# First projections in two passes over the contraction, with filler matmuls ahead of the attention units

## The chip, the cores and the metric

The kernel runs on all 8 cores of one Trainium2 chip. Each core computes its own 128 rows of the output, with no exchange between cores. The metric is the device time of the slowest core in microseconds; the time before is the median of 3 runs.

## What is computed

Two post-norm transformer layers on x of shape (4, 256, 512), all in fp32. The part that the change touches is the first layer's attention:

```python
q = (x @ Wq + bq).reshape(B, S, 32, 16).transpose(0, 2, 1, 3)
k = (x @ Wk + bk).reshape(B, S, 8, 16).transpose(0, 2, 1, 3)     # then repeated 4 times, v too
v = (x @ Wv + bv).reshape(B, S, 8, 16).transpose(0, 2, 1, 3)
scores = jnp.einsum('bhqd,bhkd->bhqk', q, k) / jnp.sqrt(16)
p = jax.nn.softmax(jnp.where(causal, scores, -1e9), axis=-1)
out = jnp.einsum('bhqk,bhkd->bhqd', p, v) ... @ Wo + bo
x = layernorm(x + out)
x = layernorm(x + x @ dequantized.T + bias)                      # then a second attention layer
x = layernorm(x + attention1(x)); x = layernorm(x + x @ ternary)
```

## The kernel before

Fp32 accuracy is kept by splitting each operand into a high part (a copy on ScalarE, in a reduced fp32 form) and a low part (what is left, on VectorE or GpSimd), and adding three products: high by high, low by high, high by low.

A core holds 256 rows of x (its own tile of 128, and the tile before it or a copy). The head of the program projects them to k, four groups of q (`q0` to `q3`) and v. Each is one 128-column tile of the weights `W0raw`, contracted over 512 in four chunks of 128 (`KC`): four matmuls of 128x256 for each of the three products, 12 in all, into one PSUM bank a tile (`A_BANK`). The tiles are taken one after the other. x comes in two halves of the contraction (`X_PARTS`), the weights tile by tile: tile 0 on ScalarE's DMA queue (followed by `first`, which holds the identity and the biases), x, tile 1, tiles 2 and 3, tiles 4 and 5 on SyncE's, then `tables` and `wo0`. ScalarE takes the high parts (L676 of x, L683 of the weights), VectorE the low parts of x (L818) and of tiles 0 and 1, GpSimd those of tiles 2 to 5 (L618). Ahead of the first projection TensorE runs 11 filler matmuls on zeros (`WARM`, L1093).

As each bank fills, ScalarE takes it with its bias (L688), VectorE takes the remainder (L833) and a second copy (L835, a CAST). After the last of q, `scores0(0)` may start (L1118), and SyncE begins the 24 small transfers that stack the heads (`stacked<-terms`, L588).

The attention of the first layer then runs as 16 units (`FIRST1`), n = 0 to 15. TensorE's order for a unit is: `unit_turn(n, 0)`, a transpose of four probability tiles (L391); `scores0(n + 3)` (L1121); the second `unit_turn`; and `values0(n - 1)` (L1135, L1137, L1142). A unit's probabilities come from its scores by a minimum on VectorE (L331), an exponential on ScalarE (L341), a reciprocal on VectorE (L348) and a multiplication on GpSimd (`unit_norm`, L358, 128x1024). `unit_turn` waits for that multiplication, and for the bank to be read by `part_lo` (L403). After unit 10, `project_out0` begins (L1157). The order on each engine is that of the code; queues run in order.

## Time and profile before

| | us |
|---|---|
| median of 3 runs (lowest and highest) | 204.51 (204.41 and 205.13) |
| the profiled execution's own time | 205.04 |
| its span, on the slowest core (core 0) | 203.2 |
| spans of the 8 cores | 198.0 to 203.2 |

| core 0 | busy us | share of the span |
|---|---|---|
| PE (TensorE matmul) | 184.6 | 91% |
| DVE (VectorE) | 156.6 | 77% |
| ACT (ScalarE) | 138.8 | 68% |
| POOL (GpSimd) | 105.3 | 52% |

The span runs from the first to the last instruction of a core; 1.84 us of the execution's own time lie around it. A busy TensorE isn't TensorE at its peak: the matmul times depend on the clock that it is granted, which the profile gives beside the busy times.

### The profile page before, as it was taken

What the parts mean: (1) busy time and instruction counts of PE and PEld (TensorE: products, weight loads), DVE (VectorE), ACT (ScalarE), POOL (GpSimd) and SP (SyncE); (2) the same over time, 40 slices, a digit from 0 to 9 for tenths busy, and PEclk for the clock granted to TensorE, in tenths of its full rate; (3) what the DMA queues carried; (4) which work ended last, traced back from release to release, by engine and by line L of the source; (5) the groups of instructions that cost most, each with busy time, mean ns of one, the idle gap of its engine ahead of it and who ended that gap; (6) DMA issues with size and microseconds to landing.
All of it is one profiled execution on the core that took longest, in us unless ns stands there. A gap on an engine that the chain in (4) does not pass through costs nothing. (4 is left out here: it accounts for less than half of the span.)

```text
span 203.2 us, 3250 instructions; the slowest of 8 cores (198.0 to 203.2 us)
## 1 busy us (share of the span) xinstructions
PE 184.6 (91%) x986; PEld 151.5 (75%) x986; DVE 156.6 (77%) x409; ACT 138.8 (68%) x367; POOL 105.3 (52%) x78
## 2 busy tenths in 40 slices
PE   7599799999999879699999899899999999997960
PEld 5499567787877658478789798788788878885840
DVE  0467775577878897976769966999998999897563
ACT  4374885699999866535485467997988798875200
POOL 8072476549737782463346032729585757636001
PEclk9979755599999999999999999999999999999997
DMA  6980799999960000627544650382958765000001
GB/s 152 249 296 16 88 227 206 199 284 295 313 218 2 3 3 0 205 87 202 203 166 185 213 205 0 73 332 61 313 177 287 213 203 181 27 2 0 5 0 52
DMA packets 5986, 30.19 MB, mean 149 GB/s; under 512 B 976, under 2 KB 1488, under 8 KB 3024
## 3 DMA queue, kind: packets, MB, share of 16 engines
q1 hardware_dynamic: 5536, 29.51, 48.6%
q10 hardware_dynamic: 432, 0.46, 0.8%
q8 instruction: 8, 0.13, 0.2%
q14 instruction: 10, 0.08, 0.1%
HBM read 27.74 MB, written 0.26 MB: 138 GB/s over the span
## 5 line engine op out<-in xcount | busy, mean ns | idle before, releaser
L358 POOL TENSOR_TENSOR scores_sb<-scores_sb,rowrec 128x1024 f32<-128x1024 f32 (+1 forms) x22 | 37.5, 1702 | 50.8 <-DVE rowrec L348 41.8
L341 ACT ACTIVATE scores_sb<-scores_sb,rowmin 128x256 f32<-128x256 f32 (+1 forms) x96 | 44.3, 464 | 8.3 <-DVE rowmin L331 7.6
L522 DVE TENSOR_TENSOR Wl<-raw,Wh 128x512 fp32r<-128x512 f32 x54 | 48.1, 920 | 0.0
L515 ACT ACTIVATE Wh<-raw 128x512 fp32r<-128x512 f32 x80 | 44.8, 627 | 1.9 <-PE bank L1157 1.7
L529 POOL TENSOR_TENSOR Wl<-raw,Wh 128x512 fp32r<-128x512 f32 x26 | 38.8, 1506 | 13.3 <-ACT Wh L515 13.3
L331 DVE CUSTOM_DVE_ANT_0 scores_sb<-bank,tables 128x256 f32<-128x256 f32 (+1 forms) x96 | 31.8, 374 | 12.9 <-issue 9.3
L399 ACT ACTIVATE PTh<-bank 128x512 fp32r<-128x512 f32 x40 | 22.9, 590 | 9.3 <-PE bank L391 9.2
L391 PE MATMUL bank<-first,scores_sb 128*128 128x128 f32 x160 | 26.1, 299 | 1.8 <-DVE scores_sb L364 1.2
L403 DVE TENSOR_TENSOR PTl<-bank,PTh 128x512 fp32r<-128x512 f32 x40 | 26.4, 677 | 0.5 <-ACT PTh L399 0.4
L391 PEld LDWEIGHTS bank<-first,scores_sb 128*128 128x128 f32 x160 | 20.2, 153 | 7.1 <-DVE scores_sb L364 1.9
L341 ACT ACTIVATION_READ_ACCUMULATOR scores_sb<-scores_sb,rowmin 128x1 f32 x96 | 18.2, 189 | 0.0
L435 POOL TENSOR_TENSOR rstd<-vareps,minus_half 128x1 f32<-128x1 f32 x5 | 3.7, 739 | 19.7 <-DVE vareps L1040 13.3
L1121 PE MATMUL bank<-stacked 48*128 48x256 f32 x56 | 12.2, 346 | 1.3 <-DMA stacked<-terms 1.2
L1050 PE MATMUL bank<-Wh,XTh 128*128 128x512 f32 x32 | 12.9, 404 | 0.0
L1051 PE MATMUL bank<-Wl,XTh 128*128 128x512 f32 x32 | 12.7, 396 | 0.0
L1052 PE MATMUL bank<-Wh,XTl 128*128 128x512 f32 x32 | 12.6, 394 | 0.0
L1121 PEld LDWEIGHTS bank<-stacked 48*128 48x128 f32 x56 | 9.0, 223 | 4.2 <-issue 2.3
L415 ACT ACTIVATE OTh<-bank 128x512 fp32r<-128x512 f32 x10 | 5.9, 594 | 9.0 <-PE bank L1302 8.2
L1135 PE MATMUL bank<-PTh,Vzh 128*128 128x512 f32 x24 | 11.7, 489 | 0.0
L1157 PE MATMUL bank<-Wh,OTh 128*128 128x512 f32 x40 | 11.6, 411 | 0.0
L1157 PE MATMUL bank<-Wl,OTh 128*128 128x512 f32 x40 | 11.1, 395 | 0.0
L1157 PE MATMUL bank<-Wh,OTl 128*128 128x512 f32 x40 | 11.0, 395 | 0.0
(131 smaller groups left out, 407.4 us busy)
## 6 DMA issues: line engine op xcount, KB each, us to landing
raw<-chunks_in SPq DMA_DIRECT2D x20, 1024.0 KB, 5.8
stacked<-terms SPq DMA_DIRECT2D x24, 80.0 KB, 3.7
W0raw<-w_in SPq DMA_DIRECT2D x2, 512.0 KB, 9.2
wo<-wo_in SPq DMA_DIRECT2D x1, 1024.0 KB, 12.7
qv<-q_vals_in SPq DMA_DIRECT2D x1, 1024.0 KB, 7.9
qs<-q_scales_in SPq DMA_DIRECT2D x1, 1024.0 KB, 10.6
scores_sb<-xt_in SPq DMA_DIRECT2D x2, 256.0 KB, 4.9
X<-x_in SPq DMA_DIRECT2D x1, 512.0 KB, 5.0
```

The source lines that it names most:

```text
L331: last = nc.vector.tensor_tensor_reduce(out=scores_sb[:, i, h, 0:w], in0=score_bank(n, half)[:, (h % 2) * S:(h % 2) * S + w], in1=table, s ...
L341: last = nc.scalar.activation(row, row, ACT.Exp, bias=rowmin[:, i, h:h + 1], scale=-1.0, accum_out=rowsum[:, i, h:h + 1])
L358: nc.gpsimd.tensor_tensor(view, view, scale, ALU.mult).then_inc(norm_done, 1)
L391: last = nc.tensor.transpose(turned_bank(p)[:, h * P:(h + 1) * P], scores_sb[:, n % SBUFS, h, part * P:(part + 1) * P], ident)
L399: nc.scalar.activation(PTh[:, p % PARTS, :], turned_bank(p)[:], ACT.Copy).then_inc(pt_hi, 1)
L403: nc.vector.tensor_tensor(PTl[:, p % PARTS, :], turned_bank(p)[:], PTh[:, p % PARTS, :].bitcast(F32), ALU.subtract).then_inc(pt_lo, 1)
L515: nc.scalar.activation(Wh[s][:, j, :], raw[(c - 2) % SLOTS][:, j, :], ACT.Copy).then_inc(w_hi, 1)
L522: nc.vector.tensor_tensor(Wl[s][:, j, :], raw[(c - 2) % SLOTS][:, j, :], Wh[s][:, j, :].bitcast(F32), ALU.subtract).then_inc(w_lo_dve, 1)
L529: nc.gpsimd.tensor_tensor(Wl[s][:, j, :], raw[(c - 2) % SLOTS][:, j, :], Wh[s][:, j, :].bitcast(F32), ALU.subtract).then_inc(w_lo_pool, 1)
L1050: nc.tensor.matmul(out_ap, lh, rh, start=start, stop=False)
L1121: last = nc.tensor.matmul(scores, stacked[rows, g // 2, h, t * P:(t + 1) * P], stacked[rows, g // 2, GRP, :], start=True, stop=True)
L1157: done = nc.tensor.matmul(out_ap, (xh, xh, xl)[kind][:, c, :], (wh, wl, wh)[kind][:, c, :], start=(first and i == 0), stop=(last and i == ...
```

## The change

The contraction of the first projections is cut in two halves. TensorE goes over all six tiles with the first half (6 matmuls a tile) and then over all six with the second half, so that six banks stay open between the passes; within a tile the order is high by high, high by low, low by high. The loads follow the same halves: x half 0, weights half 0 in three transfers, x half 1, weights half 1 in two. The splits are eight pieces instead of six: tiles 0 and 1 of each half alone (128x256), tiles 2, 3 and 4, 5 in pairs (128x512). VectorE takes pieces 0, 1, 2, 4 and 5, GpSimd pieces 3, 6 and 7. ScalarE splits all pieces before it takes the first bank. VectorE no longer waits for `first` ahead of its first splits. There are 13 fillers ahead of the projections instead of 11, and 23 new ones behind them: 4 before and 8 after `scores0(2)`, then 5, 4 and 2 within units 0, 1 and 2.

```diff
@@ -84,10 +84,14 @@
 LOADED = CHUNKS[2:]
 SLOTS = 4
 SPLIT_SLOT = [c if c < 4 else c % 2 if c < 8 else (c + 2) % 4 for c in range(len(CHUNKS))]
-WARM = 11
-W0_DVE = 2
-W0_LOADS = ((0,), (1,), (2, 3), (4, 5))
+WARM = 13
+WARM_RAMP = {"scores1": 4, "scores2": 8, 0: (3, 2), 1: (2, 2), 2: (1, 1)}
 X_PARTS = 2
+HC = KC // X_PARTS
+W0_LOADS = ((0, (0, 1)), (0, (2, 3)), (0, (4, 5)), (1, (0, 1)), (1, (2, 3, 4, 5)))
+W0_PIECES = ((0, (0,)), (0, (1,)), (0, (2, 3)), (0, (4, 5)), (1, (0,)), (1, (1,)), (1, (2, 3)), (1, (4, 5)))
+W0_DVE = (0, 1, 2, 4, 5)
+W0_POOL = (3, 6, 7)
 WF_AT = {8: 0, 9: 1, 10: 2, 11: 3}
 WF_HI_AT = {10: 0, 11: 1, 12: 2, 13: 3}
 SPLIT1 = 2
@@ -563,19 +567,27 @@
             order = [None] + CHUNKS[CHUNKS.index("Q3"):]
             return (order[2 * g:2 * g + 2] + [None, None])[:2]
...
         @block.sync
         def _(sp):
-            def load_w0(i):
-                tiles = slice(W0_LOADS[i][0], W0_LOADS[i][-1] + 1)
-                sp.dma_start(W0raw[:, tiles], w0_in[:, tiles]).then_inc(w0_loaded[i], 16)
-
-            for i in range(X_PARTS):
+            def load_x(i):
                 sp.dma_start(xt[:, xt_part(i)], xt_in[:, xt_part(i)]).then_inc(xt_loaded[i], 16)
-            load_w0(1)
-            load_w0(2)
-            load_w0(3)
+
+            load_x(0)
+            load_w0(sp, 1)
+            load_w0(sp, 2)
+            load_x(1)
+            load_w0(sp, 3)
+            load_w0(sp, 4)
             sp.dma_start(tables[:], tables_in).then_inc(tables_loaded, 16)
             sp.dma_start(wo0[:], wo0_in).then_inc(wo0_loaded, 16)
@@ -613,9 +625,10 @@
...
+            for i in W0_POOL:
+                hold(pool, w0_hi, i + 1)
+                part, tiles = w0_piece(i)
+                nc.gpsimd.tensor_tensor(W0l[:, part, tiles], W0raw[:, part, tiles], W0h[:, part, tiles].bitcast(F32),
                                         ALU.subtract).then_inc(w0_lo_pool, 1)
             unit_norm(pool, 0)
             wo0_split_lo(pool, 0)
@@ -675,32 +688,30 @@
...
-            act.dma_start(W0raw[:, 0:1], w0_in[:, 0:1]).then_inc(w0_loaded[0], 16)
+            load_w0(act, 0)
             act.dma_start(first[:], first_in).then_inc(first_loaded, 16)
             x_split(0)
-            w0_split(0)
+            for i in range(4):
+                w0_split(i)
             x_split(1)
-            w0_split(1)
-            w0_split(2)
-            w0_split(3)
+            for i in range(4, 8):
+                w0_split(i)
             act.wait_ge(bk_scaled, 1)
             q_or_k("k", GRP, bk_s[:])
             for i in range(GRP):
-                if i + 4 < 6:
-                    w0_split(i + 4)
                 q_or_k(f"q{i}", i, first[:, P + i:P + i + 1])
             wo0_split_hi(act, 0)
             wo0_split_hi(act, 1)
...
@@ -835,13 +847,15 @@
                 nc.vector.tensor_copy(terms[again][:, j, :], terms[0][:, j, :].bitcast(F32)).then_inc(hi_copied, 1)
             nc.vector.memset(OTh[:, 0].bitcast(F32), 0.0).then_inc(zeros_set, 1)
+            x_split(0)
+            w0_split(0)
+            w0_split(1)
+            w0_split(2)
             v.wait_ge(first_loaded, 16)
             nc.vector.tensor_scalar(bk_s[:], first[:, P + 4:P + 5], -SCALE0, None, ALU.mult).then_inc(bk_scaled, 1)
-            x_split(0)
-            w0_split(0)
             x_split(1)
-            for m in range(1, W0_DVE):
-                w0_split(m)
+            w0_split(4)
+            w0_split(5)
             def wf_split(i):
@@ -1051,42 +1065,33 @@
                 nc.tensor.matmul(out_ap, lh, rl, start=False, stop=False)
                 return nc.tensor.matmul(out_ap, ll, rh, start=False, stop=stop)
...
+            def project0(what, m, part):
+                bank = banks[A_BANK[a_use(what)]]
+                pe.wait_ge(x_hi, part + 1)
+                wait_w0_hi(part, m)
+                for c in range(HC):
+                    nc.tensor.matmul(bank[:, 0:S], W0h[:, part, m, c, :], XTh[:, part * HC + c, :],
+                                     start=(part == 0 and c == 0), stop=False)
+                pe.wait_ge(x_lo, part + 1)
+                for c in range(HC):
+                    nc.tensor.matmul(bank[:, 0:S], W0h[:, part, m, c, :], XTl[:, part * HC + c, :],
+                                     start=False, stop=False)
+                wait_w0_lo(part, m)
+                for c in range(HC):
+                    last = nc.tensor.matmul(bank[:, 0:S], W0l[:, part, m, c, :], XTh[:, part * HC + c, :],
+                                            start=False, stop=(part == X_PARTS - 1 and c == HC - 1))
+                if part == X_PARTS - 1:
+                    last.then_inc(a_full, 1)
             def warm_up(count):
                 for _ in range(count):
@@ -1094,10 +1099,11 @@
             pe.wait_ge(zeros_set, 1)
             warm_up(WARM)
-            project0("k", 0)
-            for i in range(GRP):
-                project0(f"q{i}", i + 1)
-            project0("v", GRP + 1)
+            for part in range(X_PARTS):
+                project0("k", 0, part)
+                for i in range(GRP):
+                    project0(f"q{i}", i + 1, part)
+                project0("v", GRP + 1, part)
             def scores0(n):
                 g, t = GROUPS[n % NKV], ORDER[n // NKV]
@@ -1195,11 +1201,17 @@
                                            ident)
             last.then_inc(a_full, 1)
             scores0(1)
+            warm_up(WARM_RAMP["scores1"])
             scores0(2)
+            warm_up(WARM_RAMP["scores2"])
             for n in range(FIRST1):
                 unit_turn(pe, n, 0)
+                if n in WARM_RAMP:
+                    warm_up(WARM_RAMP[n][0])
                 if n + 3 < FIRST1:
                     scores0(n + 3)
+                if n in WARM_RAMP:
+                    warm_up(WARM_RAMP[n][1])
                 for part in range(1, parts_before(n + 1) - parts_before(n)):
                     unit_turn(pe, n, part)
                 if n == T_X1:
```

On TensorE, at the start of the program. `bank2` takes k, `bank3` takes q0; `W0h` and `W0l` are the high and low parts of the weights, `XTh` and `XTl` those of x. Before:

```order
L1093 MATMUL bank7<-OTh 128x512 x11
L1067 MATMUL bank2<-XTh,W0h 128x256 x4
L1075 MATMUL bank2<-XTh,W0l 128x256 x4
L1081 MATMUL bank2<-XTl,W0h 128x256 x4
L1067 MATMUL bank3<-XTh,W0h 128x256 x4
L1075 MATMUL bank3<-XTh,W0l 128x256 x4
L1081 MATMUL bank3<-XTl,W0h 128x256 x4
```

Now, from q3 (`bank0`) and v (`bank6`) of the first pass into the second pass (`bank2`, which is k again); line numbers are those of the changed kernel:

```order
L1083 MATMUL bank0<-XTh,W0h 128x256 x2
L1087 MATMUL bank0<-XTl,W0h 128x256 x2
L1091 MATMUL bank0<-XTh,W0l 128x256 x2
L1083 MATMUL bank6<-XTh,W0h 128x256 x2
L1087 MATMUL bank6<-XTl,W0h 128x256 x2
L1091 MATMUL bank6<-XTh,W0l 128x256 x2
L1083 MATMUL bank2<-XTh,W0h 128x256 x2
L1087 MATMUL bank2<-XTl,W0h 128x256 x2
L1091 MATMUL bank2<-XTh,W0l 128x256 x2
```

The 72 matmuls are the same in number; each tile's 12 stand in two groups of 6, with the other five tiles between them, so that no bank is full before the second half of the data is there.

On TensorE, from the second `scores0` to the second unit. Before:

```order
L1118 MATMUL bank<-terms 128x256 x12
L1121 MATMUL bank<-stacked 128x256 x4
L391 MATMUL bank<-first,scores_sb 128x128 x4
L1121 MATMUL bank<-stacked 128x256 x4
L391 MATMUL bank<-first,scores_sb 128x128 x8
L1121 MATMUL bank<-stacked 128x256 x4
L391 MATMUL bank<-first,scores_sb 128x128 x4
```

Now:

```order
L1124 MATMUL bank<-terms 128x256 x12
L1098 MATMUL bank<-OTh 128x512 x4
L1127 MATMUL bank<-stacked 128x256 x4
L1098 MATMUL bank<-OTh 128x512 x8
L395 MATMUL bank<-first,scores_sb 128x128 x4
L1098 MATMUL bank<-OTh 128x512 x3
L1127 MATMUL bank<-stacked 128x256 x4
L1098 MATMUL bank<-OTh 128x512 x2
L395 MATMUL bank<-first,scores_sb 128x128 x8
L1098 MATMUL bank<-OTh 128x512 x2
L1127 MATMUL bank<-stacked 128x256 x4
L1098 MATMUL bank<-OTh 128x512 x2
```

The fillers (L1098) stand between the transposes (L395, before L391) and the scores (L1127, before L1121); nothing else changes place.

On ScalarE, at the start of the program. Before, and then now:

```order
L676 ACTIVATE XTh<-scores_sb 128x512
L683 ACTIVATE W0h<-W0raw 128x512 x3
L688 ACTIVATE terms<-bank,bk_s 128x256
L683 ACTIVATE W0h<-W0raw 128x512
L688 ACTIVATE terms<-bank,first 128x256
L683 ACTIVATE W0h<-W0raw 128x512
L688 ACTIVATE terms<-bank,first 128x256 x3
```

```order
L696 ACTIVATE W0h<-W0raw 128x256 x2
L696 ACTIVATE W0h<-W0raw 128x512 x2
L689 ACTIVATE XTh<-scores_sb 128x512
L696 ACTIVATE W0h<-W0raw 128x256 x2
L696 ACTIVATE W0h<-W0raw 128x512 x2
L701 ACTIVATE terms<-bank,bk_s 128x256
L701 ACTIVATE terms<-bank,first 128x256 x4
```

The five banks are taken in one row behind the last split, where before two splits stood between them.

## Rows read from the trace of the kernel before

**Rows 1.** The page's slices: granted TensorE clock, tenths of full speed

```profile
PEclk9979755599999999999999999999999999999997
```

**Rows 2.** Cores: span and mean granted clock

```profile
core 0: 203.2 us, clock 0.943
core 3: 198.0 us, clock 0.968
core 7: 202.8 us, clock 0.952
```

**Rows 3.** Timeline, TensorE, core 7: start us, us, engine, line, operation, count

```profile
20.26 0.64 PE L1075 MATMUL bank<-XTh,W0l 128*128 128x256 f32 x4
20.73 0.64 PE L1081 MATMUL bank<-XTl,W0h 128*128 128x256 f32 x4
21.30 1.68 PE L1118 MATMUL bank<-terms 16*128 16x256 f32 x12
25.49 0.74 PE L1121 MATMUL bank<-stacked 48*128 48x256 f32 x4 [0.53 <-DMA stacked<-terms]
27.60 1.11 PE L391 MATMUL bank<-first,scores_sb 128*128 128x128 f32 x4 [1.38 <-POOL scores_sb L358]
31.11 1.08 PE L391 MATMUL bank<-first,scores_sb 128*128 128x128 f32 x4 [0.20 <-DVE PTl L403]
36.68 0.60 PE L391 MATMUL bank<-first,scores_sb 128*128 128x128 f32 x4
37.21 0.73 PE L1121 MATMUL bank<-stacked 48*128 48x256 f32 x4
37.87 0.66 PE L391 MATMUL bank<-first,scores_sb 128*128 128x128 f32 x4
38.84 0.39 PE L1135 MATMUL bank<-PTh,Vzh 128*128 128x512 f32 x1
39.07 0.39 PE L1137 MATMUL bank<-PTh,Vzl 128*128 128x512 f32 x1
39.76 0.60 PE L391 MATMUL bank<-first,scores_sb 128*128 128x128 f32 x4
61.90 1.16 PE L1157 MATMUL bank<-Wh,OTh 128*128 128x512 f32 x4
```

**Rows 4.** Timeline, ScalarE, GpSimd and VectorE, core 7

```profile
11.97 1.15 ACT L683 ACTIVATE W0h<-W0raw 128x512 fp32r<-128x512 f32 x2 [0.92 <-DMA W0raw<-w_in]
12.74 5.11 POOL L618 TENSOR_TENSOR W0l<-W0raw,W0h 128x512 fp32r<-128x512 f32 x4 [8.00 <-ACT W0h L683]
13.38 0.62 ACT L683 ACTIVATE W0h<-W0raw 128x512 fp32r<-128x512 f32 x1
14.01 1.40 DVE L835 CAST terms<-terms 128x256 fp32r<-128x256 f32 x1
20.49 0.48 DVE L833 SCALAR_TENSOR_TENSOR terms<-bank,first,terms 128x256 fp32r<-128x256 f32 x1 [0.74 <-ACT terms L688]
20.89 0.28 DVE L835 CAST terms<-terms 128x256 fp32r<-128x256 f32 x1
28.74 1.89 POOL L358 TENSOR_TENSOR scores_sb<-scores_sb,rowrec 128x1024 f32<-128x1024 f32 x1
```

**Rows 5.** Windows, core 7: busy us (count) of each engine, granted clock, DMA share, GB/s

```profile
12.00:14.00 2.00, 2.00 (x12) 2.00 (x11) 0.39 (x1) 2.00 (x4) 1.25 (x2) 0.50 1.01 342
26.00:28.00 2.00, 0.62 (x4) 0.42 (x4) 2.00 (x12) 1.81 (x8) 2.00 (x2) 0.58 0.82 126
36.00:38.00 2.00, 2.00 (x12) 1.47 (x11) 0.16 (x1) 0.69 (x3) 2.00 (x2) 0.86 1.23 172
```

**Rows 6.** Timeline, core 0: fillers, last DMA of the weights, and TensorE's marks

```profile
1.45 4.90 PE L1093 MATMUL bank<-OTh 128*128 128x512 f32 x11 [1.45 <-DVE OTh L837]
...
12.46 0.63 ACT L683 ACTIVATE W0h<-W0raw 128x512 fp32r<-128x512 f32 x1 [0.19 <-DMA W0raw<-w_in]
...
18.92 1.68 PE L1118 MATMUL bank<-terms 16*128 16x256 f32 x12
```

**Rows 7.** Timeline, TensorE, core 3: first scores and first output projection

```profile
16.75 1.69 PE L1118 MATMUL bank<-terms 16*128 16x256 f32 x12
...
57.16 1.16 PE L1157 MATMUL bank<-Wh,OTh 128*128 128x512 f32 x4
```

More of the change, by code:

```diff
@@ L676, in x_split, with w0_split @@
                 nc.scalar.activation(XTh[:, xt_part(i)], xt[:, xt_part(i)], ACT.Copy).then_inc(x_hi, 1)
-            def w0_split(m):
-                for i, tiles in enumerate(W0_LOADS):
-                    if m == tiles[0]:
-                        act.wait_ge(w0_loaded[i], 16)
-                nc.scalar.activation(W0h[:, m], W0raw[:, m], ACT.Copy,
-                                     scale=-SCALE0 if m == 0 else 1.0).then_inc(w0_hi, 1)
+            def w0_split(i):
+                part, tiles = w0_piece(i)
+                for j, (load_part, load_tiles) in enumerate(W0_LOADS):
+                    if part == load_part and tiles.start == load_tiles[0]:
+                        act.wait_ge(w0_loaded[j], 16)
+                nc.scalar.activation(W0h[:, part, tiles], W0raw[:, part, tiles], ACT.Copy,
+                                     scale=-SCALE0 if tiles.start == 0 else 1.0).then_inc(w0_hi, 1)
             def q_or_k(what, j, bias):
@@ L1052, in three @@
                 return nc.tensor.matmul(out_ap, ll, rh, start=False, stop=stop)
-            def a_bank(what):
-                k = a_use(what)
-                before = [j for j in range(k) if A_BANK[j] == A_BANK[k]]
-                if before:
-                    pe.wait_ge(a_read, before[-1] + 1)
-                return banks[A_BANK[k]]
-            def hi_hi(bank, m):
-                pe.wait_ge(w0_hi, m + 1)
-                for c in range(KC):
-                    if m == 0 and c % (KC // X_PARTS) == 0:
-                        pe.wait_ge(x_hi, c // (KC // X_PARTS) + 1)
-                    nc.tensor.matmul(bank[:, 0:S], W0h[:, m, c, :], XTh[:, c, :], start=(c == 0), stop=False)
@@ L1085, in project0, with wait_w0_lo, wait_w0_hi @@
-            def project0(what, m):
-                bank = a_bank(what)
-                hi_hi(bank, m)
-                lo_hi(bank, m)
-                hi_lo(bank, m)
+            def wait_w0_lo(part, m):
+                i = [part == p and m in tiles for p, tiles in W0_PIECES].index(True)
+                if i in W0_DVE:
+                    pe.wait_ge(w0_lo, W0_DVE.index(i) + 1)
+                else:
+                    pe.wait_ge(w0_lo_pool, W0_POOL.index(i) + 1)
+            def wait_w0_hi(part, m):
+                pe.wait_ge(w0_hi, [part == p and m in tiles for p, tiles in W0_PIECES].index(True) + 1)
```

42 lines of the change are left out of this document (17 added, 25 removed).

## The prediction

> **What bounds the kernel now.** I read the granted clock of the slices first, then the cores, then TensorE's timeline on the latest cores. The slices stand at 9 or 10 tenths but for the third, and the fifth to the eighth, which are at 5 to 7 [rows 1]: between about 20 and 40 us TensorE runs at the lower of its two levels (1.2 instead of 2.4 GHz). The cores differ by 5.2 us and the one with the highest clock is the shortest [rows 2]. From the first output projection on they do not differ: core 7 starts it at 61.90 and spans 202.8, core 3 starts it at 57.16 and spans 198.0, both 140.9 us later [rows 2, 3, 7]. So everything that moves the time lies before that row, and whatever is gained there arrives at the end whole. Call S the start of the first scores (L1118): 21.30 on core 7, 18.92 on core 0, 16.75 on core 3 [rows 3, 6, 7]. From S to the output projection core 7 takes 40.6 us and core 3 40.4.
>
> The trace shows two losses. In the head, the projections are late for want of data, and on core 7 they still ran at 0.50 in the window at 12 us [rows 5]. In the ramp, TensorE is idle for most of the window at 26 us (0.62 of 2 us busy), the clock falls to 0.50 there and is back at about 36.3 [rows 5]. A unit at the low clock took 5.57 us (31.11 to 36.68), one at the full clock 3.08 (36.68 to 39.76) [rows 3].
>
> **The head, step by step, on core 7.** The bytes are the same, so I let the last weight transfer land when it must have landed before: at 13.38 at the latest, when ScalarE took that data without a wait; on core 0 the same transfer was waited for until 12.46 [rows 4, 6]. The last two pieces on ScalarE take 1.15 (two of 128x512 [rows 4]): 14.5. GpSimd does pieces 6 and 7 at 5.11/4 = 1.28 each [rows 4], from 13.9 to 16.5. TensorE's second pass needs 36 matmuls of 0.12 at the full clock (four in 0.47 [rows 3]), 4.2 us; its last two tiles wait for piece 7, so v ends at about 16.5 + 8 x 0.12 = 17.5, where before it ended at 21.2. But the first scores also wait for VectorE to read q3. ScalarE now takes k only behind piece 7, so all five reads come in a row. VectorE's read of k lies at 15.0 to 15.5, and its CAST will wait for GpSimd: the one that met GpSimd's split took 1.40, one alone 0.28 [rows 4]. It ends at 16.5. Each q then costs 0.40 + 0.28 = 0.68 (20.49 to 20.89, and the CAST [rows 4]); q3 is read at 16.5 + 3 x 0.68 + 0.48 = 19.0, so S = 19.2 after a hand-over of 0.2. That is 2.1 earlier than before. Bounds: 0 if the transfers land later by as much as the new order gains; 3.0 if they land at 12.46 as on core 0. On core 0 the same chain gives 18.3, only 0.6 earlier. The 2 extra fillers cost 0.9 at the most (11 took 4.90 [rows 6]) and end near 7.2; the first pass has slack until the second half lands, so I cost them at nothing. VectorE's earlier splits of half 0 are hidden for the same reason. The smaller pieces add two instructions on ScalarE in the time in which it waits for transfers.
>
> **The ramp, in times after S, on core 7.** The second scores end at 3.65 (25.49 less 0.53 idle, less 21.30). A filler of 512 columns costs 0.23 at the full clock (38.84 to 39.07) and 0.45 at the low one (4.90/11) [rows 3, 6]. Four fillers: 4.6. The stacked heads land at 4.2 after S (25.49 [rows 3]), so `scores0(2)` doesn't wait; 0.66 (37.21 to 37.87 [rows 3]): 5.25. Eight fillers: 7.1. The first transpose came at 6.3 before, when GpSimd was ready (27.60 [rows 3]); it is now 0.8 later, behind the fillers. Unit 0: 0.53 + 0.69 + 0.66 + 0.46 + 0.41 = 2.75, so 9.85; the next transpose waited for VectorE's low part at 9.81 before (31.11 [rows 3]), and GpSimd's next multiplication ends at 30.63 = 9.33 [rows 4]. I take 10.05, since that low part stands behind the minima of scores that come later. So the nine fillers and late start of unit 0 are paid by waits that were there anyway. Unit 1 at the full clock: 3.08 + 4 x 0.23 = 4.0, so 14.05; unit 2: 3.08 + 0.46, so 17.6. Before, unit 3 started at 39.76 = 18.46. From there 22.14 us to the output projection [rows 3], unchanged: 39.7 after S. That is 0.9 less than before on core 7, where the clock was already back for unit 2. On cores where it came back later the gain is larger.
>
> Sum for core 7: 202.8 - 2.1 - 0.9 = 199.8. Core 0: 18.3 + 39.7 + 140.9 = 198.9, and 0.4 more if its stacked heads land 4.9 after S as they do now. The late cores stay the late ones: span 199.8. The profiled execution took 205.04 with a span of 203.2, 1.84 around it; its own time would be 201.6. The median of the runs shown is 204.51, 0.53 below that execution. I forecast **201.1**.
>
> SyncE's transfers of the stack are issued in a row and don't get faster; they start earlier with S. The later units ask for them at 3 us each, and each group takes about 2 us to issue, so I see no wait there. Core 3's early output projection shows that the data behind the ramp are there at 57.2 at the least [rows 7], which is the earliest that a core has so far; the late cores come to 58.9.
>
> **A rule weighed.** After unit 1 the clock stays at 10 tenths to the end, with eight transposes in each unit of 3.08 us (0.53 + 0.41 [rows 3]); it came back in a stretch that was busy with transposes, scores and values together [rows 5]. The Trainium skill, "TensorE: Matmul & The Clock Gate", section "Part 4: PE-mode transpose", says that transposes do not count as busy for the clock in the same way. By that rule units 0 and 1, in which values are still missing, would lean on the fillers alone; by the rows, which show no unit without other matmuls, neither is excluded. It bears on the third rival.
>
> **Rivals.**
> - *The clock falls once more, for a short stretch.* TensorE is idle between the fillers and the stack on cores where that lands late, and unit 0 waits for VectorE. A drop over unit 1 alone costs 5.57 - 3.08 = 2.5 and four fillers at 0.45 instead of 0.23, 0.9: at most 3.4, half of it if the stretch is halved. One core suffices, as the slowest counts. Against it: nearly all idle time of the window at 26 us is filled. Time: about 203.2.
> - *The head gives nothing.* The new order puts x half 1 behind two weight transfers; if the transfers land together rather than in order, piece 7 and with it everything is as late as the last one, and S stays at 21.30 on core 7. Then 21.30 + 39.7 + 140.9 = 201.9, time 203.2. For it: on core 0 the head gain is only 0.6 already. The Trainium skill ("DMA: Bandwidth & Descriptors", "Queues, rings and completion order") says that completion isn't in the order of issue for one queue. No row of before shows two of these transfers landing out of order.
> - *Slower: the clock falls as before and the fillers run at the low clock.* Place: between `scores0(1)` and unit 2. Price: 8 fillers at 0.45 make 3.6, the scores 1.15, so the first transpose is at 9.3 instead of 6.3; unit 0 takes 5.4 and unit 1 5.57 + 1.8 = 7.4, so unit 2 starts at 22.1, where it was at 15.4: 6.7 later, 0.5 more for unit 2's, less the head's 2.1: +5, time 209.6. A microsecond of TensorE at the low clock costs half a microsecond, so it decides from about 7 us of low clock: below that the total is still below 204.5. For it: the page's rule on transposes, by this kernel's own times; against it: with fillers TensorE would be busy without a break from 5 us after S, and before the clock came back within 9 us of a stretch busy like that (27.6 to 36.3).
> - *The change doesn't do what it says* (fillers placed where nothing was idle): excluded by the window at 26 us.
>
> **How the numbers follow.** Forecast 0.62, with a range of its own of 199.8 to 202.2 (the head's gain 3.0 or 1.3 instead of 2.1; 0.4 either way in the ramp). Short drop 0.16, 203.2. No head gain 0.12, 203.2. Slower 0.10, 209.6. A measurement here tells about 0.5% from no change, 1.0 us: faster is below 203.5. The forecast is faster whole; of the short drop 0.10 is, of the missing head gain 0.09: 0.81. Same: the rest of these two, 0.08. Slower: 0.11, the third rival and a hundredth of longer drops. The range reaches from 199.7 to 204.0; what lies outside is the third rival and a tenth of the rest.
>
> **What would show it.** In the changed profile: the granted clock at 10 tenths in the slices from 20 to 40 us on every core; S at 18 to 19.5 on all; the first transpose directly behind the eighth filler; VectorE's five reads and copies in a row, with the first CAST of over 0.9; units 1 and 2 at 4.0 and 3.5 us; and 140.9 us from the first output projection to the end. The forecast is wrong if a late core has a stretch at 0.50 behind S, if the second pass waits for data beyond 14 us, or if those 140.9 us grow because a transfer is awaited later.

## The result: slower, and where the trace shows it

| us | before | changed |
|---|---|---|
| median of the runs | 204.46 (204.22 to 205.13, 4 runs) | 211.26 (207.29 to 218.57, 4 runs) |
| ratio to before, 95% interval | | 1.018 (1.009 to 1.026) |
| the profiled execution's own time | 205.04 | 207.29 |
| its span, slowest core | 203.2 (core 0) | 205.5 (core 5) |
| forecast | | 201.1 (199.7 to 204.0) |

Two of the four changed runs (213.41 and 218.57) had the cores of a part of the chip at a lower clock throughout; the ratio and all times and core counts below leave such runs and cores out, and the two that remain here took 207.29 and 209.11. The change makes the kernel slower by 1.8%, where 1.7% faster was forecast. The time lies outside the range.

The page of the changed kernel, for its slowest core: the granted clock in 40 slices, and the busy times.

```profile
PEclk9979759999999979999999999999999999999998
PE 188.1 (92%) x1011; PEld 153.9 (75%) x1011; DVE 155.7 (76%) x412; ACT 139.7 (68%) x369; POOL 104.0 (51%) x77
```

Against [rows 1] the low stretch is shorter: two slices (7, 5) where before had four. That alone reads like a success. But it is not gone, and there is a new low slice, the fifteenth, near 75 us.

The cores of the changed kernel (span, mean granted clock):

```profile
core 3: 204.5 us, clock 0.966
core 5: 205.5 us, clock 0.963
core 7: 201.7 us, clock 0.973
```

Core 7 went from 202.8 [rows 2] to 201.7: its first scores start 4.3 us earlier than before, and 3.2 of that are lost again between there and the output projection (40.6 before, 43.8 now), though its mean clock rose from 0.952 to 0.973. Core 3, the quickest of before with 198.0, is now at 204.5.

TensorE of the slowest core from the first scores to the first transposes (start us, us, engine, line, operation, count, idle time before):

```profile
19.40 1.69 PE L1124 MATMUL bank<-terms 16*128 16x256 f32 x12 [0.38 <-DVE terms L845]
21.02 0.44 PE L1200 MATMUL bank<-first,VTf 128*128 128x128 f32 x2
21.39 1.68 PE L1124 MATMUL bank<-terms 16*128 16x256 f32 x12
23.00 2.04 PE L1098 MATMUL bank<-OTh 128*128 128x512 f32 x4
24.97 1.22 PE L1127 MATMUL bank<-stacked 48*128 48x256 f32 x4
26.12 3.78 PE L1098 MATMUL bank<-OTh 128*128 128x512 f32 x8
29.70 0.70 PE L395 MATMUL bank<-first,scores_sb 128*128 128x128 f32 x4
```

From 19.40 to 29.70 TensorE never waits, and yet the fillers take 2.04/4 = 0.51 and 3.78/8 = 0.47 each, where they take 0.23 at the full clock. The first transpose comes 10.3 us behind S = 19.40; 6.3 before, 7.1 in the forecast. The windows of the same core (busy time of PE, PEld, DVE, ACT, POOL, then the granted clock, DMA share, GB/s):

```profile
20.00:22.00 2.00, 2.00 (x17) 1.70 (x16) 1.48 (x8) 1.05 (x4) 0.00 (x0) 1.00 0.53 79
22.00:24.00 2.00, 2.00 (x13) 1.68 (x12) 1.26 (x8) 2.00 (x9) 0.23 (x1) 0.77 0.83 90
24.00:26.00 2.00, 2.00 (x7) 1.25 (x5) 0.91 (x6) 1.77 (x8) 2.00 (x2) 0.50 1.10 159
28.00:30.00 2.00, 2.00 (x7) 1.51 (x6) 0.00 (x0) 0.00 (x0) 1.51 (x1) 0.52 1.09 274
```

TensorE is busy 2.00 of 2.00 us throughout, and its clock falls from the upper level (2.4 GHz) to the lower (1.2 GHz) at about 23.1, 3.7 us behind S (a mean of 0.77 over 22 to 24). All 8 cores do this, 1.8 to 3.8 us behind S, and stay low for 6.7 to 10.2 us, until 29.9 here. What stood ahead of the fall is visible in the timeline: matmuls that use 16 of the array's 128 rows (`16*128`), 24 in all.

The kernel before had shown it too. On its core 2, S is 20.02 (two rows of TensorE's timeline, then a window with the same columns as above):

```profile
21.99 1.87 PE L1118 MATMUL bank<-terms 16*128 16x256 f32 x12
24.20 1.22 PE L1121 MATMUL bank<-stacked 48*128 48x256 f32 x4 [0.33 <-DMA stacked<-terms]
22.00:24.00 2.00, 1.86 (x13) 1.57 (x12) 1.40 (x8) 2.00 (x9) 0.00 (x0) 0.84 1.04 129
```

A mean of 0.84 over 22 to 24 puts the fall at about 23.3, 3.3 us behind S, and TensorE's first wait begins at 23.86 only. Core 5 of before is the same (3.4 us behind S, no wait ahead of the fall).

The second low slice, on the same core, 50 us later:

```profile
72.88 0.62 PE L1183 MATMUL bank<-first,X 128*128 128x128 f32 x4
74.72 1.11 PE L395 MATMUL bank<-first,scores_sb 128*128 128x128 f32 x4 [1.22 <-DVE scores_sb L368]
75.48 2.05 PE L1163 MATMUL bank<-Wh,X1h 128*128 128x512 f32 x4
77.34 0.80 PE L1163 MATMUL bank<-Wl,X1h 128*128 128x512 f32 x2
```

Four matmuls take 2.05 where core 0 of the same execution has 1.17 for the same row. There are waits of 0.64 and 1.22 us around the last transposes; before has them too, at the same places of the program. Cores 2, 4 and 5 fall there and take 142.3 to 142.6 us from the first output projection to the end; the other five take 140.9 to 141.1, and all eight took 140.8 to 140.9 before.

The sum for the slowest core: S 19.40, from there to the output projection 43.82 (63.22), from there to the end 142.28: 205.5. The forecast had 19.2, 39.7 and 140.9. So the loss lies in the ramp (4.1) and in the tail (1.4), and not in the head.

### The profile page after: what moved, and what is told of

It is laid out like the page before. It is cut to its first block and busy times, and to the rows that moved or that the text cites. A ratio compares the mean times of both kernels' runs of the same rounds, so it can differ in the third digit from the quotient of the medians.

```text
span 205.5 us, 3315 instructions; the slowest of 8 cores (201.7 to 205.5 us)
## 1 busy us (share of the span) xinstructions
PE 188.1 (92%) x1011; PEld 153.9 (75%) x1011; DVE 155.7 (76%) x412; ACT 139.7 (68%) x369; POOL 104.0 (51%) x77
## 5 line engine op out<-in xcount | busy, mean ns | idle before, releaser
L362 POOL TENSOR_TENSOR scores_sb<-scores_sb,rowrec 128x1024 f32<-128x1024 f32 (+1 forms) x22 | 37.5, 1703 | 51.6 <-DVE rowrec L352 42.6
L345 ACT ACTIVATE scores_sb<-scores_sb,rowmin 128x256 f32<-128x256 f32 (+1 forms) x96 | 44.5, 466 | 8.6 <-DVE rowmin L335 8.1
L395 PE MATMUL bank<-first,scores_sb 128*128 128x128 f32 x160 | 23.7, 279 | 1.9 <-DVE scores_sb L368 1.2
L395 PEld LDWEIGHTS bank<-first,scores_sb 128*128 128x128 f32 x160 | 19.0, 143 | 6.4 <-DVE scores_sb L368 1.9
L1098 PE MATMUL bank<-OTh 128*128 128x512 f32 x36 | 15.3, 568 | 1.5 <-DVE OTh L849 1.5
L1098 PEld LDWEIGHTS bank<-OTh 128*128 128x128 f32 x36 | 9.3, 276 | 4.0 <-DVE OTh L849 1.5
L424 DVE TENSOR_TENSOR OTl<-bank,OTh 128x512 fp32r<-128x512 f32 x10 | 6.9, 689 | 6.2 <-ACT OTh L419 6.1
```

The lines of the kernel that those rows point to most:

```text
L345: last = nc.scalar.activation(row, row, ACT.Exp, bias=rowmin[:, i, h:h + 1], scale=-1.0, accum_out=rowsum[:, i, h:h + 1])
L362: nc.gpsimd.tensor_tensor(view, view, scale, ALU.mult).then_inc(norm_done, 1)
L395: last = nc.tensor.transpose(turned_bank(p)[:, h * P:(h + 1) * P], scores_sb[:, n % SBUFS, h, part * P:(part + 1) * P], ident)
L1098: nc.tensor.matmul(banks[7][:], OTh[:, 0, 0, :], OTh[:, 0], start=True, stop=True)
```

## The experiments

Theory 1: the clock falls because the first scores use 16 of 128 rows, however busy TensorE is; fillers behind them come too late and run at half the speed. Rivals: another cause outside TensorE (theory 2); fillers on zeros don't count (theory 3); the head's new order.

Where one number per core is given for "the ramp", it is the start of the first output projection less S, from each core's timeline; "the tail" is the rest of the span. The time of before in the same series is 203.8 to 206.4, mostly 204.0 to 204.6.

**1. The two halves of the change apart.** The head alone (`WARM_RAMP` all zero):

```diff
-WARM_RAMP = {"scores1": 4, "scores2": 8, 0: (3, 2), 1: (2, 2), 2: (1, 1)}
+WARM_RAMP = {"scores1": 0, "scores2": 0}
```

> The changed kernel with its two-pass head and 13 first fillers, but none of the 23 fillers in the ramp. Theory 1 (narrow matmuls: the clock falls because the 24 matmuls of the first two scores read 16 of 128 rows, and the fillers stand behind them, too late, and then run at the low clock): the clock falls about 3 to 4 us after the first scores as with the fillers, the first transpose comes at 6.3 us after the first scores instead of 10.3, and the clock stays low longer, about 10 us; slowest core about 202 to 204, time 203 to 205.5. Theory 2 (the head's new order is what costs, by a burst at its end): the time stays near 207 to 209. Rival (fillers are neutral, the loss is the second fall of the clock at 72 to 77 us): the tails are 142.3 on some cores here too, and the time is 205 to 207.

The fillers alone (the head of before, `WARM = 11`, the same 23 fillers in the ramp):

```diff
+WARM_RAMP = {"scores1": 4, "scores2": 8, 0: (3, 2), 1: (2, 2), 2: (1, 1)}
...
             scores0(1)
+            warm_up(WARM_RAMP["scores1"])
             scores0(2)
+            warm_up(WARM_RAMP["scores2"])
...
```

> The kernel before, with its one-pass head and 11 first fillers, plus the 23 fillers of the ramp. Theory 1: the clock falls 3 to 5 us after the first scores, the 12 fillers around the third scores take 0.45 each, the first transpose comes 9 to 10.5 us after the first scores instead of 6.3, and unit 3 starts about 21.5 to 23 after them; with the first scores at up to 21.4 on the late cores this gives 21.4 + 22 + 22.1 + 140.9 = 206.4 and a time near 208. Theory 2 (the head costs): no slower than before, 204.5 or less.

Measured: the head alone 203.6 and 204.3 (before in the same series 204.6, one run), slowest span 201.8 against 202.8; S at 16.2 to 18.8 on the 8 cores (16.8 to 21.4 in the profile of before), ramp 40.4 to 42.6, the clock down from 1.3 to 4.5 us behind S. The fillers alone 207.8 and 208.2, ramp 42.1 to 45.2 on seven cores, where the clock falls 2.7 to 5.0 us behind S. On the eighth, core 7, the clock didn't fall, and its ramp was 40.6. So the fillers cost over 3 us with the old head too, and the clock falls without the new one: the head's order is not the cause. What the head gives, half a microsecond or so, isn't clear of the spread of before.

**2. The rows of the first scores.** All 128 rows in place of 16 in `scores0(0)` and `scores0(1)`, same count, columns and time. This changes the values of these scores (they sum over all heads). Without fillers, and with the 23 of the change:

```diff
-matmul(scores, terms[q][own_rows, h, t * P:(t + 1) * P], terms[k][own_rows, GRP, :], ...)
+matmul(scores, terms[q][:, h, t * P:(t + 1) * P], terms[k][:, GRP, :], ...)
```

> As the run with the head alone, but the 24 matmuls of the first two scores contract over all 128 rows instead of 16 (this sums eight heads' scores, so their values change; number, columns and times of the matmuls are the same). Theory 1: the clock holds through these matmuls and falls later or not at all, at the earliest 5 us after the first scores, in the idle time around the third scores. Theory 2 and a theory that only the idle time behind the scores matters: the fall comes at the same place, 3 to 4 us after the first scores.

> The changed kernel with all its fillers, and the 24 matmuls of the first two scores over all 128 rows (values change as before). Theory 1: the granted clock holds at 1.00 from the projections to the end of the ramp on all cores, the fillers take 0.23 each, the first transpose comes at 7.1 after the first scores and the first output projection at 39.7, as the forecast had them; with first scores at 17 to 19.7 the slowest core is at 198 to 201 and the time 200 to 202.5. If narrow rows are not the cause, the clock falls at 3 to 4 us after the first scores and the time stays near 207 to 209.

Measured: without fillers 203.0 to 203.1, the clock falls later, 6.0 to 8.6 us behind S, and with 2.2 to 2.7 us of waits between S and the fall. With fillers 203.8 and 204.3, and in the profile the clock holds through the ramp on all 8 cores (core 3 was low in its head and came back 0.3 us behind S). The timeline of its core 0:

```profile
18.53 1.69 PE L1124 MATMUL bank<-terms 128*128 128x256 f32 x12 [0.95 <-DVE terms L845]
20.20 1.68 PE L1124 MATMUL bank<-terms 128*128 128x256 f32 x12
21.71 1.09 PE L1098 MATMUL bank<-OTh 128*128 128x512 f32 x4
23.67 2.12 PE L1098 MATMUL bank<-OTh 128*128 128x512 f32 x8
25.62 0.60 PE L395 MATMUL bank<-first,scores_sb 128*128 128x128 f32 x4
29.23 0.63 PE L395 MATMUL bank<-first,scores_sb 128*128 128x128 f32 x4 [0.55 <-DVE PTl L407]
```

The twelve scores take 1.69, as with 16 rows; the eight fillers 2.12 instead of 3.78; the first transpose is at S + 7.1, the forecast's own number. Against the changed kernel the edit alters nothing but the rows of these 24 matmuls, so this pair shows the cause: 8 of 8 cores fall with 16 rows, none with 128. And the fillers do their work once the rows are full: without them the clock still falls, behind the waits; with them it holds. But unit 1 starts at S + 10.7 (29.23), not 10.05, and the ramp is 40.4 to 40.6, not 39.7. Even with the clock held, it is no shorter than core 7 had before (40.6).

**3. Fillers between the narrow matmuls.** If TensorE's share of full-height work decides, full-height fillers among the 16-row matmuls should help. Six of them (with 8 more in the ramp), then sixteen (with 7 more). The edit for six:

```diff
+BETWEEN = {(0, 1): 1, (0, 3): 1, (1, 0): 1, (1, 1): 1, (1, 2): 1, (1, 3): 1}
...
                                 last = nc.tensor.matmul(scores, ..., start=(i == 0), stop=(i == 2))
+                            if (n, h) in BETWEEN and h % 2 == 0:
+                                warm_up(BETWEEN[n, h])
...
                     last.then_inc(scores_ready, 1)
+                    if (n, 2 * half + 1) in BETWEEN:
+                        warm_up(BETWEEN[n, 2 * half + 1])
```

> The changed kernel with 13 instead of 23 of the later fillers: 6 of them between the first score matmuls (which use 16 of 128 rows): one after each half of scores0(0), one after each head of scores0(1); then 1 behind scores0(2), 3 and 2 in unit 0, 1 and 1 in unit 1. The result is the full one. Theory 1 (the clock falls because TensorE does nothing but 16-row matmuls for over 3 us): the granted clock holds from S to unit 1 on all or nearly all cores, first transpose at S+6.3 to 7.1, unit 3 at S+18 to 18.6, time 201 to 202.5. Theory 2 (the clock falls for a cause outside TensorE's work, as other engines' load behind the head): it falls at S+3 as before, first transpose S+7 to 8, unit 3 near S+21.5, time 205 to 207. Half way: it falls later, at S+5 to 6, on some cores.

> As the run with fillers between the first scores, but 2 fillers after every head of scores0(0) and scores0(1), 16 in all, and none behind scores0(2). Theory 1: if 6 fillers don't hold the clock and 16 do, it is the share of full-height work that counts; the 10 more fillers cost 10 x 0.23 = 2.3 us at the full clock on the way to scores0(2), so scores0(2) at S+7.2 and the first transpose at S+7.9 if the clock holds on all cores: unit 3 S+19.3, time 203. Theory 2: the clock falls near S+3 all the same, fillers at 0.45, first transpose beyond S+9, time 207 or more.

Measured: 208.2 to 209.5 for six (1.020, 1.013 to 1.027) with the clock down on all 8 cores, 212.3 for sixteen, and 215.7 in the execution that was profiled. My expectation of 201 to 202.5 fell: six were not enough, and each filler put in is paid double once the clock is down. The run with sixteen split the cores. Its core 0 and then its core 1, same columns as above:

```profile
20.00:22.00 2.00, 2.00 (x10) 1.32 (x11) 0.35 (x3) 1.09 (x4) 0.00 (x0) 1.00 0.80 90
22.00:24.00 2.00, 2.00 (x11) 1.24 (x10) 0.58 (x4) 1.36 (x5) 0.00 (x0) 1.00 1.05 154
```

```profile
20.00:22.00 2.00, 2.00 (x9) 1.38 (x8) 0.78 (x4) 0.30 (x1) 0.00 (x0) 0.85 0.58 85
22.00:24.00 2.00, 2.00 (x6) 1.12 (x6) 0.00 (x0) 0.79 (x4) 0.00 (x0) 0.50 1.14 120
```

The same instructions in the same order, TensorE busy without a break in both: on core 0 the clock held to the end of the ramp (43.0 from S to the output projection), on the other seven it fell and stayed low until 38 to 48 us (49.8 to 54.2). With sixteen the same program goes either way; what decides it on a core, these runs don't show.

**4. Are fillers on zeros the reason?** The kernel with six fillers between the scores, its ramp fillers on projected data:

```diff
-matmul(banks[7][:], OTh[:, 0, 0, :], OTh[:, 0], ...)
+matmul(banks[7][:], terms[0][:, 0, 0:P], terms[0][:, 0:2, :], ...)
```

> The kernel with 6 fillers between the first scores, but all ramp fillers multiply projected data (terms: the high parts of q0 by q0 and q1) in place of zeros; the 13 at the start still take zeros. It tells whether the content of a filler counts. Theory 1 (rows of the first scores decide; content doesn't matter): as the run with zeros: clock falls 3 to 4 us after S on 7 or 8 cores, third scores at S+9.2 to 10.5, unit 3 at S+22 to 25, slowest span 205 to 207. Theory 3 (products with zeros don't hold the clock): it holds on most cores, third scores at S+5.8, unit 3 at S+18.4, slowest span 200 to 202.5.

Measured: 209.2 (one run). In the profile the clock falls on all six cores that can be read (0 to 5), 3.2 to 4.9 us behind S, and the ramp is 43.2 to 45.4. Its core 1:

```profile
20.00:22.00 2.00, 2.00 (x11) 1.39 (x12) 1.37 (x7) 1.09 (x4) 0.00 (x0) 1.00 0.58 85
22.00:24.00 2.00, 2.00 (x8) 1.14 (x8) 0.59 (x5) 1.36 (x5) 0.00 (x0) 0.82 1.14 120
24.00:26.00 2.00, 2.00 (x6) 1.24 (x6) 0.77 (x6) 1.09 (x4) 1.39 (x1) 0.50 0.91 141
```

Theory 3 falls: data in place of zeros doesn't keep the clock here, and fillers on zeros were enough in experiment 2.

**5. Full height with the same values.** GpSimd copies k's two parts for heads 0 and 2 (16 rows each) into zeroed buffers of 128 rows (in `PTh`, which is free until unit 0). The scores then multiply all 128 rows of q by a k that is zero outside its own 16, which adds zeros to the sum.

```diff
+nc.vector.memset(PTh[:, 0:2].bitcast(F32), 0.0).then_inc(kz_zeroed, 1)
...
+pool.wait_ge(kz_ready, 2 * j + k)        # copies one by one
+nc.gpsimd.tensor_copy(PTh[g * HD0:(g + 1) * HD0, j, k * S:(k + 1) * S],
+                      terms[k][g * HD0:(g + 1) * HD0, GRP, :].bitcast(F32)).then_inc(kz_ready, 1)
...
-matmul(scores, terms[q][own_rows, h, ...], terms[k][own_rows, GRP, :], ...)
+matmul(scores, terms[q][:, h, ...], PTh[:, UNSTACKED.index(g), k * S:(k + 1) * S], ...)
```

> The changed kernel with a full result and full-height first scores: k's two parts for heads 0 and 2 are copied by GpSimd (4 copies of 16x256) into a zeroed buffer of 128 rows, so that scores0(0) and scores0(1) multiply all 128 rows of q by a k that is zero outside its 16. Theory 1 (what counts is how many rows a matmul uses): the clock holds in the ramp on all 8 cores, first transpose S+7.1, output projection S+40.5, slowest span 200 to 202, time 202 to 203.8; rows of zeros count as rows. Theory 3 (what counts is data that aren't zero): the clock falls at S+3 as in the changed kernel, though 128 rows are used, output projection S+43.5, time 206 to 208. If the copies are late, S is later than the last copy of q: PE idle ahead of L1130 over 0.96, from GpSimd.

Measured: 202.7 to 204.0 (7 runs), ratio 0.993 (0.989 to 0.997). The clock holds through the ramp on all 8 cores, ramp 40.4 to 40.5. Core 5 of this run has S at 19.37, core 5 of the changed kernel at 19.40, so their windows can be laid side by side:

```profile
20.00:22.00 2.00, 2.00 (x19) 2.00 (x19) 1.49 (x8) 0.70 (x3) 0.00 (x0) 1.00 0.53 79
22.00:24.00 2.00, 1.82 (x11) 1.28 (x11) 1.27 (x6) 2.00 (x9) 0.27 (x1) 1.00 0.82 90
24.00:26.00 2.00, 2.00 (x11) 1.62 (x12) 2.00 (x12) 1.81 (x9) 2.00 (x2) 1.00 1.09 159
```

TensorE's busy time, VectorE's and the DMA rate are nearly the same as in the changed kernel's windows up to 24 us (2.00, 1.48, 79 and 2.00, 1.26, 90); TensorE waits more here (1.82), not less. The clock is 1.00 and 1.00 against 1.00 and 0.77. By the edit, what differs is the height of the 24 matmuls and GpSimd's copies ahead of them. And 112 of the 128 rows of k are zeros: what counts is the rows that the instruction spans, whether k's part of them is zero or not. This pair speaks against theories 2 and 3 both.

**6. The second fall.** Six matmuls over 128 rows are put into the two late waits (they read `Vzh` and write a bank that is free by then): two ahead of the last product of unit 12's values, four behind the transposes of X.

```diff
+            def warm_late(count):
+                pe.wait_ge(scores_read, 2 * (FIRST1 - 2) + 2)
+                for _ in range(count):
+                    nc.tensor.matmul(banks[1][:], Vzh[:, 0, 0:P], Vzh[:, 0, 0:512], start=True, stop=True)
...
+                if n == T_X1 - 2:
+                    warm_late(2)
...
                 if n == T_X1:
                     turn_x(X1_TURN[0], LN["attn0", 0])
+                    warm_late(4)
```

With the head alone, with the six fillers between the scores, and with the changed kernel:

> The two-pass head without fillers in the ramp, and 6 fillers over 128 rows late in the first layer, in idle time that stands there: 2 ahead of the last product of the values of unit 12, 4 behind the transposes of the normed X. They tell where the second fall of the clock (68 to 78 us on 1 to 3 of 8 cores, 1.5 us each) comes from. If those idle gaps (0.64 and 1.22 us) are its cause: no window below 1.00 between 65 and 80 us on any core, tail 140.8 to 141.0 on all 8, slowest span 201.5, time 203.3. If it is chance or another cause: it is there on 1 to 3 cores again, tail 142.4 there, time 203.6 to 204.5. If the fillers delay: tail 141.2 or more everywhere.

> Both: fillers between the first scores and the 6 late fillers. If theory 1 holds and the late gaps cause the second fall: clock at 1.00 from S to 140 us on all cores, spans 197.5 to 200, time 200 to 202, faster than the kernel before by 1 to 2%. If theory 1 alone: 201 to 203.5. If neither: 205 to 208.

> The changed kernel with the 6 late fillers and nothing else. Late waits cause the second fall: none on 8 cores, tails 140.8 to 141.1; the ramp's loss stays (output projection at S+43.8 to 45.3), time 206 to 207.5, slowest span 204.5. Another cause: 2 or 3 cores at tail 142.3 again, time 207 to 209.

Measured: the head with them 203.5; the interleaved kernel 207.7 to 210.4 (1.021, 1.010 to 1.030; the clock falls in its ramp as before, 44.5 and more on the six cores that can be read); the changed kernel 206.5 to 207.2 (1.013, 1.010 to 1.015) with a ramp of 43.8 to 45.4 and all tails 140.8 to 141.0. Core 5 of the last, at the place shown above:

```profile
71.70 1.19 PE L1103 MATMUL bank<-Vzh 128*128 128x512 f32 x4
73.18 0.66 PE L395 MATMUL bank<-first,scores_sb 128*128 128x128 f32 x4 [0.29 <-DVE scores_sb L368]
73.60 1.17 PE L1171 MATMUL bank<-Wh,X1h 128*128 128x512 f32 x4
```

The wait of 1.22 is down to 0.29 behind four fillers, and the four matmuls take 1.17 instead of 2.05. Counted over the profiles, one execution of each kernel: without the late fillers 15 of 86 readable cores fall there (changed 3, head alone 2, fillers alone 2, full height with fillers 2, masked 3, masked with 14 fillers 3; before and four others none), with them 0 of 46. So the fall comes of this stretch with its two waits, and filling the waits removes it. Between the waits stand transposes; whether the waits would do it without them, no run tells. On which core it comes differs from profile to profile, and I can't say what decides it.

**7. Which fillers pay, once the clock holds.** Masked k, with fewer ramp fillers: 14 and late ones; none and late ones; 14 without late ones; 9 and late ones.

```diff
-WARM_RAMP = {"scores1": 4, "scores2": 8, 0: (3, 2), 1: (2, 2), 2: (1, 1)}
+WARM_RAMP = {"scores1": 4, "scores2": 5, 0: (2, 1), 1: (1, 1)}
```

> As before this one (masked k, full height), with 14 instead of 23 ramp fillers (4 and 5 around the third scores, 2 and 1 in unit 0, 1 and 1 in unit 1: only what fills the waits seen without fillers) and the 6 late fillers in the first layer's last waits. Theory 1: clock at 1.00 from S on, first transpose S+6.4, output projection S+39.8 to 40.2 (0.3 to 0.7 less than with 23), no second fall, tails 140.8 to 141.0, slowest span 199 to 201, time 201 to 202.8: 1% faster than before. Theory 3: output projection S+42 to 43.5, time 204.5 to 206.

> Masked k, the two-pass head, the 6 late fillers, no fillers in the ramp. The clock falls late (S+5.5 to 8.5) as it did with full-height scores and no fillers, output projection at S+40 to 41.5, tails 140.8 to 141.0, slowest span 200 to 201.5, time 202.5 to 203.3. Against the lean one it tells what the ramp's fillers are worth once the first scores are full height: by the forecast's sum 0.9 us and more, by the runs so far between -0.5 and 0.8. Theory 3: clock falls at S+3, time 203.5.

> The fastest kernel so far (masked k, 14 ramp fillers) without its 6 late fillers. Late waits cause the second fall: windows below 1.00 at 66 to 76 us with tails of 142.3 to 142.5 on 1 to 4 of the 8 cores, slowest span 1.0 to 1.5 above that of the kernel with them, time 201 to 202. Chance or another cause: no such core, time 200, as with them. The ramp is the same: output projection at S+38.6 on all cores.

> As the fastest kernel so far, without the 5 fillers in units 0 and 1; the 9 around the third scores stay. If the fillers in the units are pure cost: clock still at 1.00, output projection at S+38.0 to 38.5, time 199.5 to 200. If they hold the clock: a fall at 28 to 34 us on some cores, output projection at S+39.5 to 41, time 201 to 202.5, as in the kernel without ramp fillers.

| masked k: ramp fillers, late fillers | time (runs) | ratio (interval) | ramp on the 8 cores | tails |
|---|---|---|---|---|
| 23, none | 202.7 to 204.0 (7) | 0.993 (0.989 to 0.997) | 40.4 to 40.5 | 142.4 to 142.5 on 3 |
| 14, none | 201.1 to 202.9 (6) | 0.987 (0.984 to 0.991) | 38.6 | 142.4 to 142.5 on 3 |
| 14, six | 199.9 and 200.2 (2) | 0.977 (0.972 to 0.983) | 38.6 | 140.8 to 140.9 |
| 9, six | 202.0 to 204.1 (3) | 0.990 (0.984 to 0.997) | 37.8 to 39.5, once 42.5 | 140.8 to 141.0 |
| 0, six | 202.1 to 203.2 (5) | 0.991 (0.987 to 0.994) | 39.9 to 41.3 | 140.8 to 141.0 |

The kernel with 14 and six is the fastest of all, 2.3% under before (interval 1.7 to 2.8%), from two runs. It beat its own expectation (201 to 202.8). Its core 1:

```profile
18.30 1.68 PE L1144 MATMUL bank<-PTh,terms 128*128 128x256 f32 x12 [0.93 <-DVE terms L857]
23.34 1.42 PE L1111 MATMUL bank<-OTh 128*128 128x512 f32 x5
24.61 0.66 PE L396 MATMUL bank<-first,scores_sb 128*128 128x128 f32 x4
28.04 0.63 PE L396 MATMUL bank<-first,scores_sb 128*128 128x128 f32 x4 [0.77 <-DVE PTl L408]
31.66 0.60 PE L396 MATMUL bank<-first,scores_sb 128*128 128x128 f32 x4
```

The first transpose is at S + 6.3 (24.61), where it was before any filler was added; unit 1 at 9.74, unit 2 at 13.36. Nine fillers less than the masked kernel with 23 save 1.9 us of ramp: 3 ahead of the first transpose (0.7), 2 in unit 0, 2 in unit 1 and 2 in unit 2. At 0.23 each they make 2.1, so nearly all of them were pure cost. But five fewer still (nine and six) let the clock go; the windows of core 2 of that run:

```profile
26.00:28.00 2.00, 1.32 (x8) 0.95 (x8) 1.28 (x5) 2.00 (x8) 2.00 (x2) 1.00 0.86 295
28.00:30.00 2.00, 1.61 (x8) 1.31 (x8) 1.75 (x8) 2.00 (x7) 1.08 (x2) 0.76 1.00 142
30.00:32.00 2.00, 2.00 (x8) 1.74 (x8) 2.00 (x11) 1.61 (x6) 1.06 (x1) 0.50 0.98 336
```

It waits in unit 0 (1.32 of 2.00 busy), falls from 28.5 on, and takes 42.5 for the ramp; cores 1 and 7 fall too, and the five others take 37.8 to 38.3, the shortest ramps of all. The slowest core counts, so 0.7 us saved on five cores was paid with 4 on one. The kernel without ramp fillers loses the clock on all 8 cores, 5.4 to 8.5 us behind S, with 1.5 to 2.5 us of waits ahead of the fall.

## Why the prediction was wrong, point by point

- **The clock in the ramp (the step that failed).** The forecast took the fall behind S for an answer to idle time (the window at 26 us, [rows 5]) and said that with fillers "TensorE would be busy without a break from 5 us after S". Busy it was, and the clock fell all the same, 1.8 to 3.8 us behind S, on all 8 cores. The forecast read the fall on core 7 alone, where 0.53 us of waiting stands ahead of the fall; cores 2 and 5 of the same trace fall with no wait ahead. What the clock falls for is the `16*128` rows: twelve matmuls, 1.68 us, twice. With 128 rows and nothing else changed, no core falls. Price on the slowest core: ramp 43.8 against 40.5 with full-height scores, 3.3 us. The Trainium skill, "TensorE: Matmul & The Clock Gate", section "Part 1: The HAM clock gate", says that the gate follows how busy TensorE has been of late; if that is the busy time of the profile, the trace disagrees (2.00 of 2.00 us busy while the clock fell); if matmuls over few rows count for less, it agrees.
- **The ramp at the full clock, a term mis-sized.** 39.7 was forecast, 40.5 measured with the clock held. The first transpose (7.1) was right. Unit 0's five fillers were said to be "paid by waits that were there anyway": unit 1 came at 10.7, not 10.05, because VectorE's low part, which it waits for, follows the late first transpose. Units 1 to 2 were 4.1 and 3.6, against 4.0 and 3.5. With 14 fillers the same chain gives 38.6. So the fillers' own cost, 1.9 us for nine of them, ate what the held clock gave: with full height the ramp is 40.4 to 40.6 with 23 fillers and 40.0 to 41.3 with none.
- **The tail of 140.9, called unchanged, missed** by 1.4 on the slowest core. It was read from cores 3 and 7 of one execution of before, in which no core fell at the late waits. The forecast named a transfer as what might lengthen it; it was the clock.
- **The head: the chain held, the start of it didn't.** Core 7's S went from 21.30 to 16.98, a gain of 4.3 where the forecast had 2.1 and at most 3.0; the latest S of all cores went from 21.43 to 19.70, and core 3 lost 3.0 (16.75 to 19.70). The forecast had 18 to 19.5 for all; measured 16.9 to 19.7. From ScalarE's last split to S the chain took 5.7 us on core 7 and 5.9 on core 5, against 5.8 in the forecast (13.38 to 19.2). What it had wrong is when the last weights are there: the last split starts at 11.2 to 11.3 on cores 0, 2, 4 and 7 and at 13.0 to 13.5 on the other four, where 13.38 was taken for core 7 and 12.46 for the earliest. Core 7, and then core 5:

```profile
11.28 1.15 ACT L696 ACTIVATE W0h<-W0raw 128x512 fp32r<-128x512 f32 x2 [0.97 <-DMA W0raw<-w_in]
```

```profile
7.42 0.63 ACT L689 ACTIVATE XTh<-scores_sb 128x512 fp32r<-128x512 f32 x1 [4.48 <-DMA scores_sb<-xt_in]
8.51 0.48 PE L1083 MATMUL bank<-XTh,W0h 128*128 128x256 f32 x2 [1.69 <-ACT W0h L696]
13.50 1.16 ACT L696 ACTIVATE W0h<-W0raw 128x512 fp32r<-128x512 f32 x2 [0.55 <-DMA W0raw<-w_in]
```

  On cores 3 and 5 the first half of x came late (ScalarE takes it at 7.42 here, at 4.52 on core 7), TensorE waited for it, and the clock fell to the lower level from 9.4 to 12.8 us. Why these cores get their data later, no run shows. So the 19.4 of the slowest core lies close to the forecast's 19.2, but on another core than the one that it was worked out for; that is partly luck.

- **The first CAST beside GpSimd held**: over 0.9 was forecast. On core 7 it took 1.29 where the next take 0.27 or 0.28 (start us, us):

```profile
13.46 1.29 DVE L847 CAST terms<-terms 128x256 fp32r<-128x256 f32 x1
15.06 0.27 DVE L847 CAST terms<-terms 128x256 fp32r<-128x256 f32 x1
```

- **The rivals.** The third, "the clock falls as before and the fillers run at the low clock", is what happened, at 0.10 the least likely of the three. Its price was 209.6; the profiled execution took 207.3. It had the first transpose at S + 9.3, as if the four fillers ahead of the third scores still ran at the full clock; they didn't, and it came at 10.3. But the clock was back near 30 us, at the start of unit 0, and not first at unit 2, so unit 2 started at 37.48, S + 18.1 instead of 22.1. Its bound, some 7 us of low clock, was rather high: core 5 had 6.8, and its span is 2.3 us over the longest of before, of which the tail's fall is 1.4. The rule on transposes beside it was not what decided in the ramp: the fall stands ahead of the first transpose. No run separates transposes from the rest of a unit, or from the two late waits.
- **A reading.** The forecast has the clock of core 7 back at about 36.3; the mean of 0.86 over 36 to 38 [rows 5] puts it at 36.6. Nothing in the sum hangs on it.

## What to carry over

A filler helps TensorE's clock only if it stands ahead of the place where the clock would fall. A run of matmuls over few rows can be that place, though the profile shows TensorE as busy: look at the `16*128` in the row, not at the busy time alone, and on all cores, not on one. In this kernel it paid to pad the narrow matmuls to the full height with zeros, and not to put fillers between them. Then add only as many fillers as the waits hold: each one beyond cost its full 0.23 us (0.45 to 0.5 where the clock had fallen), while five too few cost 4 us on one core of eight.

## What the runs showed of the hardware that I had not expected

- The clock fell 1.8 to 5.0 us behind the start of 24 matmuls with 16 of 128 rows, with TensorE busy from there to the fall, on 8, 8 and 7 of 8 cores (the changed kernel, the same with late fillers, the fillers alone); with 128 rows, 112 of them zeros on one side, on none of 24 (masked kernels with 23 or 14 fillers).
- Full-height fillers between them didn't hold it: 6 on none of 8 cores, 16 on one of 8. In the changed kernel the clock came back 9.8 to 13.0 us behind S, on core 5 at the end of eight fillers in a row.
- Waits of 0.64 and 1.22 us with transposes between them went with a fall on 17% of the cores (15 of 86), 1.5 us each. The profile of before has none, so one profile of a kernel can miss it.
- Four GpSimd copies of 16x256, each of which waits for the one before, take 2.06 us, 0.5 each, though only 16 partitions are used:

```profile
16.05 2.06 POOL L642 CAST PTh<-terms 16x256 fp32r<-16x256 f32 x4
```
